# Two graphs' edge tables: the other one sorted and scattered first

**Profile.** How to read it: one execution, slowest core, us unless ns; L and a number is a source line. 1 busy time by engine, 2 the same in 40 slices (tenths; PEclk the granted TensorE clock), 3 DMA queues, 4 the chain that set the end, 5 groups by cost and what they waited for, 6 DMA issues and landing times. The chain is left out here.

```text
span 6875.4 us, 68008 instructions
## 1 busy us (share of the span) xinstructions
PE 5020.6 (73%) x21099; PEld 3431.8 (50%) x21099; DVE 2764.7 (40%) x5212; ACT 2085.1 (30%) x4033; POOL 1508.9 (22%) x1742
## 2 busy tenths in 40 slices
PE   2420139546799896879997698994876769898798
PEld 1310017431177785766775123223764558685576
DVE  8331000239811203872123898976861120202311
ACT  5000000127811002552222687883551100102122
POOL 1567662234165260100000212110101100000000
PEclk9855559767899998988998898997987989899899
DMA  9200014354400243540000444433533244250000
GB/s 381 102 1 1 14 25 135 91 166 153 123 1 0 67 137 119 187 127 6 0 0 33 149 160 129 158 113 124 188 94 109 75 122 133 71 141 27 29 0 19
DMA packets 388733, 637.01 MB, mean 93 GB/s; under 512 B 108260, under 2 KB 196832, under 8 KB 383008
## 3 DMA queue, kind: packets, MB, share of 16 engines
q1 hardware_dynamic: 351296, 627.40, 28.7%
q0 software_dynamic: 37216, 7.08, 0.7%
HBM read 529.09 MB, written 105.20 MB: 92 GB/s over the span
## 5 line engine op out<-in xcount | busy, mean ns | idle before, releaser
L1119 PE MATMUL l2g_a_agg_acc<-all_x,l2g_a_h 128*65 128x512 f32 (+1 forms) x1400 | 644.1, 585 | 23.8 <-ACT l2g_a_agg_flat L1144 21.1
L814 PE MATMUL l3g_agg_acc<-l3g_rows,l3g_agg_counts 128*128 x2500 | 557.7, 387 | 3.9 <-DMA l3g_agg_counts<-table 3.6
L814 PEld LDWEIGHTS l3g_agg_acc<-l3g_rows,l3g_agg_counts 128*128 128x128 f32 x2500 | 485.2, 194 | 74.9 <-issue 6.4
L370 POOL DMA_INDIRECT table<-first_count,first_cell x416 | 412.2, 991 | 347.8 <-issue 295.8
L370 POOL DMA_INDIRECT far<-all_nil,all_far_cell x416 | 405.2, 974 | 366.2 <-issue 128.6
L1217 DVE SCALAR_TENSOR_TENSOR all_x<-all_x,l2g_a_agg_counts 128x512 f32<-128x512 f32 (+1 forms) x700 | 405.0, 626 | 116.5 <-ACT all_x L1167 115.9
L814 PE MATMUL l0g_agg_acc<-first_h,l0g_agg_counts 128*128 x1250 | 322.8, 411 | 148.8 <-issue 124.7
L1156 ACT ACTIVATE l2g_a_agg_z<-l2g_a_agg_z 128x512 f32<-128x512 f32 (+1 forms) x700 | 344.3, 538 | 141.4 <-PE l2g_a_agg_z L1099 116.2
L814 PEld LDWEIGHTS l0g_agg_acc<-first_h,l0g_agg_counts 128*128 128x128 f32 x1250 | 255.9, 206 | 215.0 <-issue 180.7
L1167 ACT ACTIVATE all_x<-l2g_a_agg_z 128x512 f32<-128x512 f32 (+1 forms) x700 | 353.6, 569 | 0.1
L370 POOL DMA_INDIRECT table<-all_count,all_cell x256 | 253.8, 991 | 346.1 <-PEq L48 196.2
(11 more groups left out here) (710 smaller groups left out, 9008.6 us busy)
## 6 DMA issues: line engine op xcount, KB each, us to landing
l3g_agg_counts<-table SPq DMA_DIRECT2D x250, 320.0 KB
l2g_a_agg_counts<-table SPq DMA_DIRECT2D x300, 256.0 KB, 4.6
table<-counting_eye_rows SPq DMA_DIRECT2D x25, 1600.0 KB, 38.2
l0g_agg_counts<-table SPq DMA_DIRECT2D x125, 320.0 KB
l1g_agg_counts<-table SPq DMA_DIRECT2D x125, 320.0 KB
l2g_a_agg_mask<-far SPq DMA_DIRECT2D x50, 800.0 KB, 4.4
l1g_gat_agg_counts<-table SPq DMA_DIRECT2D x150, 256.0 KB, 4.8
l2g_b_agg_counts<-table SPq DMA_DIRECT2D x150, 256.0 KB, 4.7
```

The costliest lines, as they stand in the source:

```text
L370: pool.indirect_dma_start(self.table, bass.IndirectOffsetOnAxis(ap=self.cell[:, b, p:p + 1], axis=0), self.count(b, p), None, bounds_check ...
L814: last = pe.matmul(acc[:, j, 0:width], counts[:, u, j * P:(j + 1) * P], rhs(k * gt + u, 0), start=False, stop=False, skip_group_check=True)
L1119: pe.matmul(to, rhs(t, r * per + h), p[:, u % n_p, 0:n], start=(t == 0), stop=(t == nt - 1), skip_group_check=True).then_inc(summed, 1)
```

**Starting point.**

| | us |
|---|---|
| median of three runs | 6830.81 (6824.89 to 6846.87) |
| profiled execution | 6877.14, span 6875.4 |
| TensorE busy | 5020.6 (73%) |
| VectorE busy | 2764.7 (40%) |
| GpSimd busy | 1508.9 (22%) |
| stage: setup and sort of graph 1 | 0 to about 217 |
| stages: norm, Gram, degrees, two products | to about 414 |
| stage: sort of graph 2, 286 scatters of graph 1 | to about 802 |
| stage: the first sum, 200 scatters of graph 2 | to about 1293 |
| stages: end of layer, norm of the next part | to about 1388 |
| stage: mask of graph 2, 48 far cells | to about 1478 |

**Computes.**

```python
# L0_gnn: graph 1, 53125 edges over 3125 nodes
#   degree, x / norm, sum over edges of (x W)[src] scaled by both degrees, plus a Gram term
# L0_ffn: graph 2, 32768 edges over 2048 nodes, graph attention that gates four experts
# L1_gnn: graph 1, a degree-scaled sum and then graph attention
# L2_gnn, L3_gnn: graph 1 again (attention twice, plain sums twice)
agg = jax.ops.segment_sum(xw[src] * norm[:, None], dst, num_segments=n)
```

**Change tried.** Graph 2 is sorted in the opening stage and its identity table written first; graph 1's sort, with the in-degrees, follows in a stage of its own. Graph 2's scatters run beside that sort and the first stages of L0_gnn, graph 1's beside the mask of graph 2 and then in a stage of their own, and the far cells begin beside the first sum. Graph 2's scatters get graph 1's window (16 scatters, two windows open, instead of 8 and one).

```diff
-        scatter2 = Scatter(order2, table2, cell2, lambda b, p: count2[:, b, p:p + 1], landed[1], (table_set[1], 16 * T2), 8, 1)
+        scatter2 = Scatter(order2, table2, cell2, lambda b, p: count2[:, b, p:p + 1], landed[1], (table_set[1], 16 * T2), 16, 2)
-        at = (12, 38, 66, 70, 100, 130)
+        at = (8, 158, 174, 190, 194, 214, scatter2.n)
...
-                scatter1.run(pool, 0, at[0])
+                scatter2.run(pool, 0, at[0])
...
+                sp.wait_ge(eye, 2)
+                set_table(sp, 1, table2, N2)
                 sp.dma_start(x[:, 0:full, :], a["x"][0:full * P, :].rearrange("(t p) d -> p t d", p=P)).then_inc(xin, 16)
-                sp.wait_ge(eye, 2)
-                set_table(sp, 0, table1, NP)
...
-                set_table(sp, 1, table2, N2)
+                set_table(sp, 0, table1, NP)
...
-            sort_edges(nc, c, block, order1, (ids[0][:, 0, :], ids[0][:, 1, :]), sems, ready, more, cell1, count1,
-                       indeg, degree, far_cell)
+            sort_edges(nc, c, block, order2, (ids[1][:, 0, :], ids[1][:, 1, :]), sems, ready, more, cell2, count2)
         sorting.__exit__(None, None, None)
-        l0_gnn_start(nc, c, x, xt0, w0, gw, h0, z0, degree, dinv, scatter1, at)
-        sorting = Scope(nc, "sorting2")
-        order2.banks(sorting)
-        with stage(nc, "sort2", *order) as (block, *sems):
+        sorting = Scope(nc, "sorting1")
+        order1.banks(sorting)
+        indeg.banks(sorting)
+        with stage(nc, "sort1", *counted, *order) as (block, *sems):
...
-            sort_edges(nc, c, block, order2, (ids[1][:, 0, :], ids[1][:, 1, :]), sems, nothing, nothing, cell2, count2)
+            sort_edges(nc, c, block, order1, (ids[0][:, 0, :], ids[0][:, 1, :]), sems, nothing, nothing, cell1, count1,
+                       indeg, degree, far_cell)
...
-                scatter1.run(pool, at[-1], scatter1.n)
+                scatter2.run(pool, at[0], at[1])
...
-                sp.wait_ge(table_set[1], 16 * T2)
+                sp.wait_ge(table_set[0], 16 * T)
                 sp.wait_ge(far_set, 16 * n_far)
...
-        l0_gnn(nc, c, x, h0, z0, bias0, table1, dinv, scatter2)
+        l0_gnn_start(nc, c, x, xt0, w0, gw, h0, z0, degree, dinv, scatter2, at[1:])
+        mask_and_degrees(nc, "m2", table2, T2, G2, far2, c.ident, None, beside=(scatter1, 0, 60))
+        with stage(nc, "cells1") as (block,):
+            scatter_beside(block, (scatter1, 60, scatter1.n))
+
+        l0_gnn(nc, c, x, h0, z0, bias0, table1, dinv, scatter_far)
...
-              beside=(scatter, 0, 200))
-    add_unit_rows(nc, "l0g_end", x, z, bias, beside=(scatter, 200, 214))
+              beside=(scatter, 0, 90))
+    add_unit_rows(nc, "l0g_end", x, z, bias, beside=(scatter, 90, 100))
...
-            beside=(scatters[0], 214, scatters[0].n))
-        mask_and_degrees(nc, "m2", tables[2], T2, G2, tables[3], c.ident, None, beside=(scatters[1], 0, 48))
+            beside=(scatter, 100, 112))
...
-                beside=(scatters[1], 48, 248))
+                beside=(scatter, 112, 316))
...
-                      beside=(scatters[1], 248, scatters[1].n))
+                      beside=(scatter, 316, scatter.n))
```

More of the change, by code:

```diff
@@ L1889, in set_table @@
                               c.eye_rows[:, NP - t * P:NP - t * P + n_pad]).then_inc(table_set[g], 16)
[L1891 to L1895, removed]
+        sorting = Scope(nc, "sorting2")
+        order2.banks(sorting)
+        with stage(nc, "start", "set", "signs_set", "pad", "xin", "ids_in", "eye", "clear", "void_set", *order) as (
                 block, set_, signs_set, pad, xin, ids_in, eye, clear, void_set, *sems):
-            indeg.bind(*sems[:len(counted)])
-            sems = sems[len(counted):]
             @block.gpsimd
@@ L1943, in _ @@
                 pool.wait_ge(sems[5], 2)
-                scatter1.run(pool, 0, at[0])
+                scatter2.run(pool, 0, at[0])
             @block.sync
             def _(sp):
-                for g, ends in enumerate(((a["src"], a["dst"]), (a["L0_ffn_edge_index"][0, :], a["L0_ffn_edge_index"][1, :]))):
+                for g, ends in ((1, (a["L0_ffn_edge_index"][0, :], a["L0_ffn_edge_index"][1, :])), (0, (a["src"], a["dst"]))):
                     for i, end in enumerate(ends):
-                        sp.dma_start(ids[g][:, i, :], end.rearrange("(p c) -> p c", p=P)).then_inc(ids_in if g == 0 else xin, 16)
+                        sp.dma_start(ids[g][:, i, :], end.rearrange("(p c) -> p c", p=P)).then_inc(ids_in if g == 1 else xin, 16)
+                sp.wait_ge(eye, 2)
+                set_table(sp, 1, table2, N2)
                 sp.dma_start(x[:, 0:full, :], a["x"][0:full * P, :].rearrange("(t p) d -> p t d", p=P)).then_inc(xin, 16)
-                sp.wait_ge(eye, 2)
-                set_table(sp, 0, table1, NP)
                 for dst, src in ((w0[:, 0], a["L0_gnn_W_gcn"].rearrange("(k p) n -> p k n", p=P)),
@@ L1978, in more @@
                 eng.wait_ge(clear, 10)
-            sort_edges(nc, c, block, order1, (ids[0][:, 0, :], ids[0][:, 1, :]), sems, ready, more, cell1, count1,
-                       indeg, degree, far_cell)
+            sort_edges(nc, c, block, order2, (ids[1][:, 0, :], ids[1][:, 1, :]), sems, ready, more, cell2, count2)
         sorting.__exit__(None, None, None)
-        l0_gnn_start(nc, c, x, xt0, w0, gw, h0, z0, degree, dinv, scatter1, at)
-        sorting = Scope(nc, "sorting2")
-        order2.banks(sorting)
-        with stage(nc, "sort2", *order) as (block, *sems):
+        sorting = Scope(nc, "sorting1")
+        order1.banks(sorting)
+        indeg.banks(sorting)
+        counted = ("low_ready", "high_made", "squared", "hot_dve", "hot_act", "used_dve", "used_act", "parted")
+        with stage(nc, "sort1", *counted, *order) as (block, *sems):
+            indeg.bind(*sems[:len(counted)])
+            sems = sems[len(counted):]
             def nothing(eng):
                 pass
-            sort_edges(nc, c, block, order2, (ids[1][:, 0, :], ids[1][:, 1, :]), sems, nothing, nothing, cell2, count2)
+            sort_edges(nc, c, block, order1, (ids[0][:, 0, :], ids[0][:, 1, :]), sems, nothing, nothing, cell1, count1,
+                       indeg, degree, far_cell)
             @block.gpsimd
             def _(pool):
-                scatter1.run(pool, at[-1], scatter1.n)
+                scatter2.run(pool, at[0], at[1])
             @block.sync
             def _(sp):
-                sp.wait_ge(table_set[1], 16 * T2)
+                sp.wait_ge(table_set[0], 16 * T)
                 sp.wait_ge(far_set, 16 * n_far)
@@ L1999, in build @@
         counting.__exit__(None, None, None)
-        l0_gnn(nc, c, x, h0, z0, bias0, table1, dinv, scatter2)
+        l0_gnn_start(nc, c, x, xt0, w0, gw, h0, z0, degree, dinv, scatter2, at[1:])
[3 more added lines that the diff above has]
+        l0_gnn(nc, c, x, h0, z0, bias0, table1, dinv, scatter_far)
         first.__exit__(None, None, None)
         for name, part in PARTS:
-            part(nc, c, a, x, (table1, far1, table2, far2), dinv, (scatter2, scatter_far))
+            part(nc, c, a, x, (table1, far1, table2, far2), dinv, scatter_far)
         with stage(nc, "end", "out") as (block, out_sem):
@@ L2067, in l0_gnn, with l0_ffn @@
               lambda t, i: z[:, ds(t, 1), :].rearrange("p a d -> p (a d)"), scale=dinv, plus=True,
-              beside=(scatter, 0, 200))
-    add_unit_rows(nc, "l0g_end", x, z, bias, beside=(scatter, 200, 214))
-def l0_ffn(nc, c, a, x, tables, dinv, scatters):
+              beside=(scatter, 0, 90))
+    add_unit_rows(nc, "l0g_end", x, z, bias, beside=(scatter, 90, 100))
+def l0_ffn(nc, c, a, x, tables, dinv, scatter):
     hd, ne = 4, 4
@@ L2128, in l0_ffn, with l1_gnn @@
         experts(nc, "l0f_moe", c, xt, x, gate, ne, [(w1, KD, 2 * KD, ACT.Gelu, None, b1)], w2, b2,
-                beside=(scatters[1], 48, 248))
-def l1_gnn(nc, c, a, x, tables, dinv, scatters):
+                beside=(scatter, 112, 316))
+def l1_gnn(nc, c, a, x, tables, dinv, scatter):
     with Scope(nc, "l1g") as s:
@@ L2159, in normal_input, with l1_ffn @@
         layernorm(nc, tag + "_ln", c, x, xn, xt, ahead=ahead, beside=beside)
-def l1_ffn(nc, c, a, x, tables, dinv, scatters):
+def l1_ffn(nc, c, a, x, tables, dinv, scatter):
     ne = 8
@@ L2202, in l1_ffn, with l2_gnn @@
                 [(ws[i], KD, KD, ACT.Relu, vec[:, i, 1], vec[:, i, 0]) for i in range(2)], ws[2], bo)
-def l2_gnn(nc, c, a, x, tables, dinv, scatters):
+def l2_gnn(nc, c, a, x, tables, dinv, scatter):
     f = "L2_gnn_"
@@ L2253, in l2_gnn, with l2_ffn @@
         add_unit_rows(nc, "l2g_end", x, agg)
-def l2_ffn(nc, c, a, x, tables, dinv, scatters):
+def l2_ffn(nc, c, a, x, tables, dinv, scatter):
     ne, fh = 8, 1024
@@ L2513, in _, with l3_gnn @@
                     link(dve.tensor_tensor(xg, xg, yg, ALU.add))
-def l3_gnn(nc, c, a, x, tables, dinv, scatters):
+def l3_gnn(nc, c, a, x, tables, dinv, scatter):
     f = "L3_gnn_"
```

(2 more changed lines are left out.)

**Outcome.** The edit cost 3.3% of the run time.

| | before | after |
|---|---|---|
| median of ten runs | 6869.65 us (6824.89 to 6881.03) | 7087.21 us (7082.70 to 7094.77) |
| ratio | | 1.0334, 95% interval 1.0311 to 1.0357 |
| profiled span | 6875.4 us | 7070.3 us |
| TensorE / VectorE / GpSimd busy | 5020.6 / 2764.7 / 1508.9 us | 4971.6 / 2770.4 / 1507.0 us |

The kernel became 217 us slower, 3.3%. The first figure for the kernel before, 6830.81 us, rested on three of its ten runs. The engines issue nearly the same instructions as before; what changed is who waits for whom.

What follows compares the result with a forecast made beforehand. Bound in turn by table initialisation, GpSimd scatter issue and matrix sums; 217 + 5 + 300 + 172 + 120 + 460 + 300 + 65 = 1639 us against 1480, 159 more, rounded to 150: 6980 us, range 6890 to 7060.

Steps and rivals of the forecast that it cites:

- the sort of graph 1 beside 150 scatters: Graph 1's sort in a stage of its own, no longer hidden under the opening's transfers: 300 us.
- The opening keeps its length: Opening stage: the same transfers go out in another order, so graph 2's shorter sort gains nothing; about 217 us stand.
- 5 more in the sum: Added after the opening's 217 us in the forecast sum of stages: 5 us, with no explanation given.
- The mask beside 60 scatters: Mask of graph 2, moved ahead of the first sum with 60 scatters: about 120 us against 90 later.
- The 356 scatters alone: Graph 1's remaining scatters ahead of the first sum, at 1.29 us each: about 460 us, all other engines idle.
- The first sum beside far cells: First sum, 491 us before: with far cells beside it, runs like the later sum with far cells, 300 us.
- Rounding 159 down to 150: Total: the 159 us more from the stage sum, rounded to 150 for doubt about how slow the sort gets.
- the norm with its products: Layer norm, Gram and two products, with 98 scatters in place of 118: 172 us instead of 196.
- behind the sum: End of that layer and the norm, after the first sum: shrink from 94 to about 65 us.
- 1480: Trace up to the graph attention of the first FFN part, where the change acts: about 1480 us before.

**Why the prediction was right in its direction and missed the range.**

It forecast 6980 us, 6890 to 7060, and slower; measured were 7087 us. The direction and the path were right. The term that failed most is the sort of graph 1 beside 150 scatters, put at 300 us and measured at 348; two smaller sizes were off as well, and one reason was wrong though its number held.

**The main cause.** The first sum begins at 1339 us in place of 802, 537 us later, and the shorter sum and the mask made earlier give back only 333. It waits for all 672 count scatters of both graphs instead of graph 1's 416, and GpSimd issues them one by one, 1.275 us each: the 256 more are 326 us. The other 211 us are longer waits ahead of the sum: at the same pace GpSimd issues nothing for 482 us of the time up to it, in place of 272. It stands idle for 103 us of this in the opening; between 226 and 1339 us it issues 664 scatters, 847 us, and waits 267 us, 152 of them in one piece for the sort of graph 1.

Two runs price the parts. With graph 1's transfers moved out of the opening the kernel took 6972 us, so the wait for them carries 115 of the 217 us. With the old order of the sorts kept, and only graph 2's scatters put ahead of the first sum and the far cells beside it, it took 7086 us, as much as with the whole change (7087). But there the sum took 401 us, not 301 as in the changed kernel, and the 256 scatters 351 us; with the 304 and 331 us that were expected for these two it would have taken about 6969 us, an estimate. By this estimate the scatters ahead of the sum cost some 100 us net and the new order about as much again; that 7086 and 7087 agree comes from the slow sum in the kernel with the old order.

**The opening keeps its length.** Right: forecast 217 us, and 5 more in the sum for which it gives no row, measured 225. With graph 1's transfers moved out of it, the opening ended at about 125 us. The new order thus leaves a wait that the old one filled with the sort of graph 1.

**The sort of graph 1 beside 150 scatters.** Right in mechanism, too small in size, and the largest miss of the sum: forecast 300 us, measured 348. Without scatters beside it the same sort took 183 us. This is the step that failed: the price of the scatters to the sort was put at too little. The slowdown lasted from about 256 to 437 us, 16 us past the last scatter, and in it the sort did not finish the first of its seven merges. VectorE's pairs of instructions came 2.80 us apart instead of 0.80 until 307 us, and then VectorE stood still for 130 us until ScalarE copied the result of a turn. Hiding 150 scatters under the sort gained 28 us.

**The mask beside 60 scatters.** Too small, it seems for the same reason: forecast 120 us, measured 138. The mask's products on TensorE took 126 us beside 60 count scatters and, with the old order of the sorts and no scatters beside them, 68. Yet in the kernel before they took 73 us beside 48 far cells.

**The 356 scatters alone.** Right: forecast 460 us, measured 461.

**The first sum beside far cells.** Right by number, 301 us for a forecast of 300, wrong by reason. The prediction held that count scatters slowed the old sum and far cells would not. With the old order of sorts and far cells beside it, the sum took 401 us, the first of its five groups of 250 products 161 in place of 60; with 40 unused products ahead of it in the changed kernel, 419 us. So the cells beside it were not what decided, and that the sum took the forecast 300 us was luck. In the changed kernel GpSimd issued its scatters at full pace when the sum began, 1.27 us each; in all four kernels with a slow first group it had slowed to about 1.40.

**The total.** Of the 107 us missed, 39 are the start: the prediction counted from 6831 us, where ten runs of the same kernel give 6870. Rounding 159 down to 150, for doubt about how slow the sort gets, made 9, and the sort came out slower. The stages made 45: the sort 48, the mask 18, the opening 3, the lone scatters and the sum 1 each, less 5 in the norm with its products, 6 behind the sum and 15 because the kernel before reaches the same point at 1495 us, not at 1480. The rest, 14, lies between the medians (218 us apart) and the profiled stretch (204).

**What to carry to other kernels.**

Count the transfers that GpSimd must issue ahead of each consumer, times the pace that the trace shows, before moving any of them: here 256 more ahead of the first use were 326 us of issue. A stage's end is set by its last engine, the transfer queue too; work that is moved out of such a stage leaves a hole, and work that is moved in gains only what fits. And scatters placed beside a chain of short instructions may hide almost nothing, since the chain can stretch by as much: measure both apart (183 and 199 us) against both together (348 us).

**What the runs showed of the hardware.**

Scatters beside other work can hold up the other engines' instructions, not their execution: some 30 us after scatters began beside the sort, VectorE's pairs went from 0.80 to 2.80 us, each instruction still 0.43 us, and later VectorE stood 130 us for a copy of ScalarE. The same sort took 183 us with the scatters taken away and 348 us beside them. In the first sum of the kernel before, TensorE's products stood mostly 2.8 us apart for over 100 us. Two-byte zeros to another array did the same to the sort as four-byte counts. DMA engines were busy 1% of the time beside the sort, so there it is not their bandwidth.

It need not happen: in the changed kernel the sum ran its 301 us beside 90 scatters without it, and with 40 small products of zeros some 480 us ahead of it the same sum took 419 us. GpSimd is held as well (73 in place of 79 scatters in 100 us). What holds the instructions is not shown. Every run here was recorded, so whether the recording has a part in it was not tried.
